# State-space scan block: the front dealt out one channel tile at a time over all engines, output additions three tiles late at batch borders, diagonal products spread out

### What does this kernel compute?

```python
# B = 4, L = 512, DI = 512, DS = 16 states, DC = 4 taps, DR = 16
def _ssm_forward(hidden_states, z, ...):
    x = jnp.einsum('ed,bld->bel', in_proj_w, hidden_states)
    xc = causal depthwise convolution of x with conv_w, 4 taps
    u = jax.nn.silu(xc + conv_b[None, :, None])
    x_dbl = jnp.einsum('ke,bel->bkl', x_proj_w, u)      # dt_lo, Bm, Cm
    delta = jax.nn.softplus(jnp.einsum('er,brl->bel', dt_proj_w, dt_lo) + dt_proj_b[None, :, None])
    A = -jnp.exp(A_log)
    # for every t: state = state * exp(delta_t * A) + delta_t * u_t * Bm_t
    #              y_t = sum over the 16 states of state * Cm_t
    y = y + D[None, :, None] * u
    y = y * jax.nn.silu(z)
    return jnp.swapaxes(y, 1, 2)

x = x + jnp.tanh(g_xattn[0]) * _ssm_forward(ctx_1024, _layernorm(x), ...)
```

### What does the change do?

- The front runs in 16 steps of one channel tile. In a step TensorE makes the input product of this tile, the projection product of the tile four steps back and the dt product of the tile eight steps back; ScalarE does the first tap, Abs (and a new Relu, from the same bank) of the tile eight back, the gate of five back and the Silu of one back.
- Relu writes max(dt, 0) into `du`, so the second dt product in `acc` goes away. VectorE computes (w + 1) - 1 itself in one pass into half of `b_ring`, so ScalarE's pass for 1 + w goes away; VectorE's four additions of 512 columns become one of 2048.
- Exp and Ln of batches 0 and 1 come before the last batch's projection is used; each Exp is followed by its Ln.
- `turned[b % 2]` serves projections and their transposes of alternate batches.
- In the scan stage `yz` comes one tile earlier (`YZ_AT`). From the second batch on, the first three additions of a batch are held back and made up at tiles 6, 9 and 12. The diagonal products stand at tiles 16, 27, 38 and 49 instead of 40 to 43.

```diff
-    YZ_AT, SKIP_AT = 7, 40
+    YZ_AT = 6
+    SKIP_AT = {16: 0, 27: 1, 38: 2, 49: 3}
+    HELD, CAUGHT_UP = 3, (6, 9, 12)
+    STEPS = B * ET
...
-        sp_w = drive
         sp_l = state
+        off = b_ring[:, 1]
...
@@ -163,6 +166,8 @@
                     sp.wait_ge(drive_done, ET * ROWS * (chunk - 1))
                 if chunk == 0:
                     sp.wait_ge(rows_out, 16 * B)
+                if chunk == 1:
+                    sp.wait_ge(lost_done, B)
                 sp.dma_start(b_ring[:, chunk % 2], b_rows[b, first:first + ROWS, :].partition_broadcast(P))\
                     .then_inc(rows_in[chunk % 2], 16)
...
@@ -223,8 +228,8 @@
                     pool.wait_ge(rows_in[chunk % 2], 16 * (chunk // 2 + 1))
                 if n == 0:
                     pool.wait_ge(du_done, b + 1)
-                if g < 2:
-                    pool.wait_ge(lost_done, B - 1 + g)
+                if g == 0:
+                    pool.wait_ge(sz_done, LT * B)
                 if g >= 2:
                     pool.wait_ge(scan_done, ET * (g - 1))
...
 
-            def sz_of(b):
-                act.wait_ge(rstd_done, 2 * b + 2)
-                for i in range(LT):
-                    nc.scalar.activation(sz[:, b, i, :], xs[:, b % 2, i, :], ACT.Silu, bias=shift[:, b % 2, i:i + 1],
-                                         scale=rstd[:, b % 2, i:i + 1]).then_inc(sz_done, 1)
+            def sz_of(b, i):
+                if i == 0:
+                    act.wait_ge(rstd_done, 2 * b + 2)
+                nc.scalar.activation(sz[:, b, i, :], xs[:, b % 2, i, :], ACT.Silu, bias=shift[:, b % 2, i:i + 1],
+                                     scale=rstd[:, b % 2, i:i + 1]).then_inc(sz_done, 1)
 
             def proj_of(b):
                 act.wait_ge(xproj_done, b + 1)
-                nc.scalar.activation(proj[:, b, :], turned[0][0:64, :], ACT.Identity, bias=one_row[:]).then_inc(proj_done, 1)
+                nc.scalar.activation(proj[:, b, :], turned[b % 2][0:64, :], ACT.Identity, bias=one_row[:]).then_inc(proj_done, 1)
 
             def c_of(b):
                 act.wait_ge(cT_done, b + 1)
-                nc.scalar.activation(c_col[:, b], turned[1][:, 0:LT * 64].rearrange("p (t c) -> p t c", t=LT)[:, :, 48:64],
+                nc.scalar.activation(c_col[:, b], turned[b % 2][:, 0:LT * 64].rearrange("p (t c) -> p t c", t=LT)[:, :, 48:64],
                                      ACT.Copy).then_inc(c_done, 1)
 
-            def abs_of(b):
-                for e in range(ET):
-                    act.wait_ge(dt_done, ET * b + e + 1)
-                    nc.scalar.activation(delta[:, b, e, :], decay[e % 2][:], ACT.Abs).then_inc(abs_done, 1)
+            def abs_of(b, e):
+                act.wait_ge(dt_done, ET * b + e + 1)
+                nc.scalar.activation(delta[:, b, e, :], decay[e % 2][:], ACT.Abs).then_inc(abs_done, 1)
+                nc.scalar.activation(du[:, b, e, :], decay[e % 2][:], ACT.Relu).then_inc(relu_done, 1)
 
             def exp_of(b):
                 act.wait_ge(abs_done, ET * (b + 1))
@@ -266,9 +271,6 @@
 
             def ln_of(b):
                 act.wait_ge(exp_done, b + 1)
-                if b >= 2:
-                    act.wait_ge(lost_done, b - 1)
-                nc.scalar.activation(sp_w[:, b % 2], delta[:, b], ACT.Copy, bias=1.0).then_inc(w_done, 1)
                 if b >= 2:
                     act.wait_ge(delta_done, b - 1)
                 nc.scalar.activation(sp_l[:, b % 2], delta[:, b], ACT.Ln, bias=1.0).then_inc(ln_done, 1)
...
-            for b in range(B):
-                for e in range(ET):
-                    tap_of(b, e)
-                    if e:
-                        u_of(b, e - 1)
-                    elif b:
-                        u_of(b - 1, ET - 1)
-                if b:
-                    proj_of(b - 1)
-                    sz_of(b - 1)
-                    c_of(b - 1)
-                    abs_of(b - 1)
-            u_of(B - 1, ET - 1)
+            for step in range(STEPS + 1):
+                if step < STEPS:
+                    tap_of(*divmod(step, ET))
+                if step >= 2 * ET:
+                    b, e = divmod(step - 2 * ET, ET)
+                    if e == 0:
+                        c_of(b)
+                    abs_of(b, e)
+                if step >= ET + 1 and step < STEPS:
+                    sz_of(*divmod(step - ET - 1, LT))
+                if step >= 1:
+                    u_of(*divmod(step - 1, ET))
+                if step % ET == ET - 1 and step >= 2 * ET - 1:
+                    proj_of(step // ET - 1)
+            for e in range(1, ET):
+                abs_of(B - 2, e)
+            for at in range(STEPS - ET - 1, STEPS):
+                sz_of(*divmod(at, LT))
+            exp_of(0)
+            ln_of(0)
             proj_of(B - 1)
-            sz_of(B - 1)
+            exp_of(1)
+            ln_of(1)
             c_of(B - 1)
-            for b in range(B - 1):
-                exp_of(b)
-            abs_of(B - 1)
-            exp_of(B - 1)
-            for b in range(B):
-                ln_of(b)
+            for e in range(ET):
+                abs_of(B - 1, e)
+            exp_of(2)
+            ln_of(2)
+            exp_of(3)
+            ln_of(3)
             for k in range(B * TILES + LAG):
                 if k < B * TILES:
...
             def delta_of(b):
-                dve.wait_ge(w_done, b + 1)
+                dve.wait_ge(exp_done, b + 1)
+                nc.vector.tensor_scalar(off, delta[:, b], 1.0, 1.0, ALU.add, ALU.subtract).then_inc(off_done, 1)
+                dve.wait_ge(off_done, b + 1)
                 dve.wait_ge(ln_done, b + 1)
-                nc.vector.scalar_tensor_tensor(delta[:, b], sp_w[:, b % 2], 1.0, delta[:, b], ALU.subtract, ALU.subtract)\
-                    .then_inc(lost_done, 1)
-                for e in range(ET):
-                    dve.wait_ge(dt_again, ET * b + e + 1)
-                    nc.vector.scalar_tensor_tensor(sp_l[:, b % 2, e, :], acc[e][:], 0.0, sp_l[:, b % 2, e, :], ALU.max, ALU.add)\
-                        .then_inc(sum_done, 1)
+                nc.vector.tensor_tensor(delta[:, b], delta[:, b], off, ALU.subtract).then_inc(lost_done, 1)
+                dve.wait_ge(relu_done, ET * (b + 1))
+                nc.vector.tensor_tensor(sp_l[:, b % 2], sp_l[:, b % 2], du[:, b], ALU.add).then_inc(sum_done, 1)
                 dve.wait_ge(lost_done, b + 1)
-                dve.wait_ge(sum_done, ET * (b + 1))
-                nc.vector.tensor_tensor(delta[:, b], sp_l[:, b % 2], delta[:, b], ALU.subtract).then_inc(delta_done, 1)
+                dve.wait_ge(sum_done, b + 1)
+                nc.vector.tensor_tensor(delta[:, b], sp_l[:, b % 2], delta[:, b], ALU.add).then_inc(delta_done, 1)
                 dve.wait_ge(delta_done, b + 1)
                 nc.vector.tensor_tensor(du[:, b], delta[:, b], u[:, b], ALU.mult).then_inc(du_done, 1)
...
-            def inproj_of(b):
-                pe.wait_ge(ctx_in[b % 2], 16 * (b // 2 + 1))
-                for e in range(ET):
-                    if b:
-                        pe.wait_ge(tap_added, (TAPS - 1) * (ET * (b - 1) + e + 1))
-                    for c in range(CT):
-                        mm = nc.tensor.matmul(acc[e][:], w_in[:, c, e * P:(e + 1) * P], ctxs[:, b % 2, c, :],
-                                              start=(c == 0), stop=(c == CT - 1))
-                    mm.then_inc(inproj_done, 1)
-
-            def xproj_of(b):
+            def inproj_of(b, e):
+                if e == 0:
+                    pe.wait_ge(ctx_in[b % 2], 16 * (b // 2 + 1))
                 if b:
-                    pe.wait_ge(proj_done, b)
-                for e in range(ET):
-                    pe.wait_ge(u_done, ET * b + e + 1)
-                    mm = nc.tensor.matmul(turned[0][0:64, :], w_x[:, e, :], u[:, b, e, :], start=(e == 0), stop=(e == ET - 1))
-                mm.then_inc(xproj_done, 1)
-
-            def dt_of(bank, b, e):
-                return nc.tensor.matmul(bank[:], w_dt[:, e * P:(e + 1) * P], proj[0:DK, b, :], start=True, stop=True)
+                    pe.wait_ge(tap_added, (TAPS - 1) * (ET * (b - 1) + e + 1))
+                for c in range(CT):
+                    mm = nc.tensor.matmul(acc[e][:], w_in[:, c, e * P:(e + 1) * P], ctxs[:, b % 2, c, :],
+                                          start=(c == 0), stop=(c == CT - 1))
+                mm.then_inc(inproj_done, 1)
+
+            def xproj_of(b, e):
+                if e == 0 and b >= 2:
+                    pe.wait_ge(c_done, b - 1)
+                pe.wait_ge(u_done, ET * b + e + 1)
+                mm = nc.tensor.matmul(turned[b % 2][0:64, :], w_x[:, e, :], u[:, b, e, :], start=(e == 0), stop=(e == ET - 1))
+                if e == ET - 1:
+                    mm.then_inc(xproj_done, 1)
 
             def turn_proj(b):
                 pe.wait_ge(proj_done, b + 1)
-                if b:
-                    pe.wait_ge(c_done, b)
```

(55 more changed lines are left out.)

### Where does the old version spend its time?

How to read it: one execution, slowest core, us unless ns; L and a number is a source line. 1 busy time by engine, 2 the same in 40 slices (tenths; PEclk the granted TensorE clock), 3 DMA queues, 4 the chain that set the end, 5 groups by cost and what they waited for, 6 DMA issues and landing times. The chain is left out here.

```text
span 1467.9 us, 19803 instructions
## 1 busy us (share of the span) xinstructions
PE 1268.9 (86%) x7106; PEld 727.9 (50%) x7107; DVE 871.2 (59%) x1246; ACT 626.6 (43%) x1067; POOL 521.3 (36%) x279
## 2 busy tenths in 40 slices
PE   7965798989899379868887478999999999999998
PEld 2321677777677335336675233444344434444443
DVE  6519999989898586536574566545543444343222
ACT  5572898989899134423443332422131113110000
POOL 0002798989986065858780211002000100000000
PEclk8865899999999689979999689999999999999999
DMA  4110112121210764665653542112200130000000
GB/s 132 64 58 0 35 53 87 58 87 39 77 58 30 261 221 144 133 185 166 195 183 120 192 138 92 58 44 86 72 1 1 31 99 1 0 1 29 0 1 29
DMA packets 50575, 119.74 MB, mean 82 GB/s; under 512 B 8143, under 2 KB 9373, under 8 KB 48322
## 3 DMA queue, kind: packets, MB, share of 16 engines
q1 hardware_dynamic: 41490, 91.70, 18.8%
q0 software_dynamic: 9008, 27.02, 6.6%
HBM read 87.30 MB, written 31.40 MB: 81 GB/s over the span
## 5 line engine op out<-in xcount | busy, mean ns | idle before, releaser
L230 POOL TENSOR_TENSOR s_drive<-s_du,s_b_ring 128x2048 f32<-128x2048 f32 x64 | 290.7, 4542 | 100.6 <-DVE s_delta L355 58.3
L387 DVE TENSOR_TENSOR_SCAN s_state<-scan_decay,s_drive 128x512 f32<-128x512 f32 x256 | 294.7, 1209 | 22.5 <-PE scan_turned L452 17.8
L452 PE MATMUL scan_turned<-s_ident,s_state 128*128 128x128 f32 x1024 | 169.4, 290 | 39.7 <-DVE s_state L387 17.2
L284 ACT ACTIVATE scan_decay<-s_delta,s_a_neg 128x512 f32<-128x512 f32 x256 | 190.7, 745 | 27.4 <-DVE s_state L387 27.3
L291 ACT ACTIVATE s_zc<-scan_turned,s_c_col 128x512 f32<-128x512 f32 x256 | 188.4, 737 | 14.9 <-PE scan_turned L452 14.8
L1771 PE MATMUL ffn_g<-f_xt,f_wg 128*128 128x512 f16 x768 | 180.5, 386 | 12.4 <-DVE f_hid L1646 11.0
L1646 DVE SCALAR_TENSOR_TENSOR f_hid<-ffn_u,f_sg 128x512 f32<-128x512 f32 x64 | 44.2, 691 | 226.5 <-PE ffn_u L1771 226.5
L1780 PE MATMUL ffn_out<-f_wo,f_h 128*128 128x512 f16 x768 | 175.6, 379 | 1.4 <-DVE f_wo L1576 1.4
L1771 PE MATMUL ffn_u<-f_xt,f_wl 128*128 128x512 f16 x768 | 176.6, 380 | 0.0
L1526 ACT ACTIVATE f_sg<-ffn_g 128x512 f32<-128x512 f32 x64 | 38.2, 597 | 321.4 <-PE ffn_g L1771 321.4
L461 PE MATMUL scan_acc<-s_ident,s_zc 128*128 128x128 f32 x1024 | 158.5, 279 | 11.0 <-DVE s_sz L370 11.0
(11 more groups left out here) (205 smaller groups left out, 1569.1 us busy)
## 6 DMA issues: line engine op xcount, KB each, us to landing
s_b_ring<-b_rows_scratch SPq DMA_DIRECT2D x16, 1024.0 KB, 4.6
expert_out_scratch<-m_xs SPq DMA_DIRECT2D x39, 256.0 KB
m_raw_up<-w_up SPq DMA_DIRECT2D x10, 512.0 KB, 6.9
m_raw_dn<-w_down SPq DMA_DIRECT2D x10, 512.0 KB, 8.1
s_drive<-x SPq DMA_DIRECT2D x4, 1024.0 KB, 6.3
s_delta<-x SPq DMA_DIRECT2D x4, 1024.0 KB, 5.2
m_xs<-x_scratch SPq DMA_DIRECT2D x4, 1024.0 KB, 12.1
m_mix<-w_out POOLq DMA_DIRECT2D x8, 512.0 KB, 7.6
```

The costliest lines, as they stand in the source:

```text
L230: nc.gpsimd.tensor_tensor(drive[:, g % 2], du[:, b], b_ring[:, chunk % 2, row, :].unsqueeze(1).broadcast_to([P, ET, L]), ALU.mult).then_in ...
L284: nc.scalar.activation(decay[k % 2][:], delta[:, b, e, :], ACT.Exp, scale=a_neg[:, e, n:n + 1]).then_inc(decay_done, 1)
L387: nc.vector.tensor_tensor_scan(state[:, g % 2, e, :], decay[k % 2][:], drive[:, g % 2, e, :], 0.0, ALU.mult, ALU.add)\
L452: mm = nc.tensor.transpose(turned[j % 2][:, e * P:(e + 1) * P], state[:, g % 2, e, i * P:(i + 1) * P], ident[:])
```

### What were the times without the change?

| what | value |
|---|---|
| time, median of 3 runs | 1467.37 us (1464.88 to 1468.61) |
| profiled execution, its own time | 1469.7 us |
| span in the trace | 1467.9 us |
| stretch 0 to 20 us: busy PE, DVE, ACT; granted TensorE clock | 14.17, 8.69, 9.39 us; 1.00 |
| stretch 20 to 40 us | 14.99, 14.62, 10.38 us; 0.71 |
| stretch 60 to 80 us | 18.19, 11.61, 11.67 us; 0.84 |
| stretch 80 to 100 us | 11.37, 0.00, 12.64 us; 0.67 |
| stretch 145 to 480 us (335 us) | 292.86, 307.55, 306.52 us; 0.95 |
| ScalarE in the front, mean of one: first tap L237, Silu L241, Abs L261 | 673, 719, 590 ns |
| gates L246, four in a row; Exp L265 and Ln L274 of one batch | 2.92 us; 1900, 1906 ns |
| TensorE at full clock, four records of L431 (two dt products); four records of L427 run at the same pace | 1.98 us |
| waits of the scans (L387) for the turns of TensorE | 17.8 us in 16 |
| waits of TensorE for `yz` (L370) | 11.0 us in 3 |

### What was predicted before the run?

The front was taken as a chain over four engines, none busy throughout, with VectorE setting the scan stage's pace. Front 31 plus scan stage 14 us, later blocks untouched, gave 45 us less: 1422 us, range 1411 to 1440 us.

### Faster or slower?

Run time went down by 1.2%.

The changed kernel took 1449.93 us (median of 4, 1445.44 to 1453.64) against 1467.49 us: ratio 0.9882, 95% interval 0.9848 to 0.9915, so 17.6 us less. Timed again without any alteration it took 1446.54 us (median of 6) against 1469.05 us: 0.9849, interval 0.9824 to 0.9875, 22.5 us less. The forecast was 1422 us, 45 us less.

A forecast was written before the change was run, and what follows sets the result against it.

The forecast's parts named there:

- The front: Stretch before the first scan: interleaving the engine chain starts the scans near 117 instead of 148.3 us, 31 us less.
- The changed scan stage: Scan stage: held-back additions and spread single products remove most of 8.2 + 8.6 us of gaps, about 14 us.
- channel-tile loop: Front's sixteen steps: from 9.9 us, eight of 3.0 and eight of 3.5 us end near 64 to 68 us.
- the tail: Between loop and first scan: about 42 us of ScalarE work, then three VectorE passes; scans start near 117 us.
- eight records of a step: TensorE in the front's loop: four input-product records at 0.43 us take 1.7 us, two other products 0.86 us each.
- The first eight steps: Start of the front's loop, from 9.9 us: eight steps of 3.0 us each.
- ScalarE's list: After the loop: Abs/Relu pairs 3.6, gates 4, Exp/Ln with loads 25.5, projection and waits 7, decay 2; about 42 us.
- three passes of VectorE: Behind the last Ln, before the first scan: VectorE adds three passes of 2.3 us.
- The table loads: ScalarE after the loop: eight loads of 1.28 us within 25.5 us of Exp and Ln; six additional ones cost 7.7 us.
- The rival of the forecast: Front: half-clock TensorE bounds sixteen steps at 6.8 us, scans start near 168, kernel about 1480 us; no chance given.

### Why was the forecast too high?

**The outcome and its cause.** The kernel became faster by 17.6 us in the first timing and 22.5 us in the second, where 45 us were forecast. The changed scan stage gave about 12 us, nearly the 14 that were forecast. The front gave 11 us instead of 31: its channel-tile loop became 12.7 us shorter, but the tail between the last Silu and the first scan stayed at 69.9 us (68.4 before), because VectorE's softplus, 48.8 us without a gap, now sets the first scan.

**The front's loop was right in its length, in part by luck.** The forecast put the end of the 16 steps at 64 to 68 us; the last Silu ended at 67.2 us. The steps with all three products took 3.97 us each instead of 3.5, and TensorE was busy for 19.86 of 20 us at a granted clock of 1.00 (2.4 GHz): it bounded them. The forecast had priced its eight records of a step at 0.43 us each, the pace of equal products in a row; here they took 0.50. The first eight steps, 2.6 us each instead of 3.0, made up for most of it.

**The tail was wrong, in one step above all.** The tail is what follows the last Silu: Exp and Ln on ScalarE, softplus on VectorE. The forecast took ScalarE's list for the chain and put behind its last Ln only three passes of VectorE, 6.9 us. Four passes stand behind a batch's Ln in the program, 9.1 us, and measured were 19.7 us (117.4 to 137.1 us), as VectorE was still at an earlier batch. VectorE needs 10.4 us a batch for softplus (one pass of 1.2 and four of 2.3 us), for four batches one after another from the first Ln on; that queue was never summed. The 20.1 us between the forecast of the first scan, 117 us, and the measured 137.1 us are made up so:

- The last Silu came 0.8 us earlier than the 68 us assumed.
- ScalarE was through with the first Ln 21.0 us after it, not 14.0: 7.0 us. It waited 2.2, 2.8 and 2.8 us for TensorE, whose last projection products stood between the dt products and which ran at a granted clock of 0.53 from 64 to 78 us although busy for 13.1 of those 14 us. A projection and a dt product together took 3.9 us there, and 2.05 us at full clock in the loop. With the dt products put ahead of the last projection products, the first scan came 6.6 us earlier, with the clock still at 0.50; a full clock in the old order was not seen.
- VectorE's queue alone, 4 x 10.4 less the first 1.2, is 40.3 us where the forecast left 35: 5.4 us.
- Contention with GpSimd: 8.5 us. The first two drives run as soon as batch 0 has its `du`, and two additions beside them took 6.47 and 6.59 instead of 2.29 us. With the drives held back until softplus was done, both took 2.29 us and softplus ended 8.5 us earlier; the first scan gained only 3.6 us of it, as it then waited for the drive. The trace of the kernel before had the sign of it, an addition of 4.30 us beside a drive, and the forecast passed over it.

0.8 taken off, 7.0 + 5.4 + 8.5 give the 20.1 us. The last two, 13.9 us, are VectorE's queue. With softplus of two batches started before the last gates instead of behind them, the first scan came 11.4 us earlier and the kernel took 1436.16 us (0.9776 of the kernel before), part of it because the drives then met an idle VectorE. That shows that the start and the length of VectorE's queue are what counted.

**The table loads mostly did not matter.** The forecast had all eight loads of 1.28 us, which ScalarE pays for alternating Exp and Ln, in its sum. All that come after the first pair lie beside VectorE's unbroken work and move nothing; ScalarE even waited 3.2 us for VectorE before its last Ln. The Trainium skill (ScalarE: Activation LUTs, What ACT_TABLE_LOAD costs) puts a switch at about 2.66 us with a drain; here the Ln starts 1.29 us after its load does and no drain is seen, so the trace gives half of that. By the same page of the Trainium skill (Table sets: the hidden batching unit) one set holds Exp and Ln both; in this program every switch between them has its load, so the set was not used.

**The contention has the form of a lock.** The first slow addition ends at 105.17 us, so that 2.29 us of work leave a start at 102.88, about where the first of two drives that share 11.78 us from 97.76 us must end (an estimate: 4.5 us for a drive alone put it at 102.3). From 105.17 us to the end of both drives at 109.54 are 4.4 us, again one drive, and then 2.2 us, about one addition, to the end of the second. The Trainium skill (SBUF — State Buffer, SBUF: two separate sides) says that a VectorE operation with two inputs in SBUF and a GpSimd operation that reads SBUF exclude each other for a whole instruction; it says the same of a VectorE operation in a two-port mode. By that rule the trace agrees: 6.47 us is a wait and then an addition of full speed. In the kernel with the early softplus a pass of 1.22 us that met a drive took 4.07 us; it has only one input, so it would fall under the second case, and no run here shows in which mode it ran.

**The scan stage was right in mechanism and nearly in size.** The forecast gave it 14 us; measured were 12.4 us in the traces and 12.7 us in the time of the kernel with this part alone. The waits of the scans fell from 22.5 to 10.7 us: the 2.1 us behind every gating and the 2.15 us at every group of products went away, while small new waits of 0.2 to 0.6 us came behind border and spread products.

**The rival of the forecast came only in part, and in other traces.** The rival was that TensorE drops to its half clock and bounds all sixteen steps at 6.8 us. In the changed kernel's trace it held the full clock in the loop, 1.00 from 20 to 60 us, where the kernel before had 0.71 to 0.84; with the products of three stages interleaved it was busy for 18.75 and 19.86 us of each 20. It fell there only when the input products had run out, soon behind a wait of 2.05 us. But in four of the six traces with the new front it stood at 0.50 for 3 to 7 us within the loop, around 35 us, and the two steps there took 1.7 to 3.3 us longer together. So the full clock of the first trace was in part luck, and the front's gain differs by some us from one execution to the next.

### What carries over to other kernels?

When work is dealt out over engines, sum every engine's own queue from the first input it gets to the moment that ends the stretch, not only the queue that was last before; the longest of them sets the end. An operation of GpSimd that may start early is not free when VectorE is then on the critical path: here two early drives cost 8.5 us of VectorE's time and saved it a wait of 4.8 us. Count events behind a slip in the clock from a fixed point of the same trace, as here from the last Silu: the first scan stood at 137.1 and 142.1 us with the same tail of 69.9 us. Parts of a change that act on separate stretches can be timed alone, and here their ratios multiplied (0.9921 x 0.9920 against 0.9849 measured).

### What did the runs show of the hardware?

- Two VectorE additions of 2.29 us each took 6.47 and 6.59 us beside two GpSimd multiplications, which took 11.78 instead of 9.0 us; held apart, both sides were back at full speed (2.29 us, and 8.95 us for two drives). VectorE's scan, which reads the decay from PSUM and the drive from SBUF, kept its 1.21 us with GpSimd busy for 282 of 319 us; the first four, with GpSimd idle, took 1.20 us.
- TensorE's granted clock stood at 0.53 on average over 14 us in which the engine was busy for 13.1 us with products of 17 rows and of 64 columns only; in the loop before, with input products of 128 rows between them, it was 1.00. Just before the fall, at 65 us, TensorE had waited 2.05 us, made four short transposes and begun a dt product. Whether the wait or the kind of products lets the clock fall was not tried. With the dt products put ahead, it rose from 0.50 to 1.00 between 77 and 78 us, in the middle of projection products (64 columns), so these alone do not keep it down.
- With nearly the same front, its last Silu began between 66.4 and 71.4 us. In four of six traces the granted clock was 0.50 for 3 to 7 us around 35 us, behind waits of TensorE of 0.7 to 2.7 us; in the two others it stayed at 1.00, though TensorE had waited 1.1 and 1.25 us at the same place. What decides it was not tried. In one of the four the first tap also came at 12.5 instead of 10.0 us.
